# A gated expert block with an int8 FFN: the bias added on the chip for every tile, and plain scatters

### Which function is being tuned?

```python
# expert of a token: min(clip(id, 0, 24999) // 6250, 3); Wg = Wu = Wd = ctx
x = x + tanh(g_xattn[0]) * expert(layernorm(x))      # silu(h Wg) * (h Wu), then Wd
h = layernorm(x)
x_q, w_q = int8(h / row_scale(h)), int8(weight / row_scale(weight))
y = (x_q @ w_q.T) * x_scale * w_scale + bias
out = x + tanh(g_ffn[0]) * y
```

### What does the change do?

GpSimd adds bias_row to every tile into one of three buffers x1b, at the end of a step; GpSimd's sum reads that buffer in place of xg; all scatters are plain; the four fills of out are gone. In VectorE's loop the load of a tile number moves from the end of the step to just behind the gated product.

```diff
@@ -181,7 +181,6 @@
         ctx_in = [sem(f"ctx_in{n}") for n in range(E + 1)]
         gathered = [sem(f"gathered{t}") for t in range(T)]
         scattered = [sem(f"scattered{b}") for b in range(4)]
-        biased_out = sem("biased_out")
         x_turned = [sem(f"x_turned{b}") for b in range(4)]
         a_turned = [[sem(f"a_turned{b}_{part}") for part in range(2)] for b in range(4)]
         consts = sem("consts")
@@ -218,8 +217,6 @@
 
         BY_DVE, BY_DVE_LAST = 4, T - 4
 
-        BIAS_STEPS = range(3, 7)
-
         BY_DMA = 6
 
         def normed_at(s):
@@ -275,13 +272,6 @@
             sp.dma_start(bias_in[:, :], ffn_bias.rearrange("(a d) -> a d", a=1).to_broadcast([P, D]))\
               .then_inc(ffn_in, 16)
             for s in range(J):
-                if s == BIAS_STEPS[0]:
-                    sp.wait_ge(bias_ready, 1)
-                if s in BIAS_STEPS:
-                    n = s - BIAS_STEPS[0]
-                    parts = T // len(BIAS_STEPS)
-                    sp.dma_start(out_rows.rearrange("(t p) d -> p t d", p=P)[:, n * parts:(n + 1) * parts, :],
-                                 bias_row[:, :].unsqueeze(1).to_broadcast([P, parts, D])).then_inc(biased_out, 16)
                 for t in normed_at(s - 1):
                     if t >= BY_DMA:
                         sp.wait_ge(R["xln"], t - BY_DMA + 1)
@@ -363,7 +353,13 @@
 
             def biased(i):
                 gp.wait_ge(R["x1"], i + E + (i == L))
-                after(gp, o_dve, i - 2 - BY_DVE_LAST)
+                if i == 0:
+                    gp.wait_ge(bias_ready, 1)
+
+                if i - 3 < BY_DVE_LAST:
+                    after(gp, R["o"], i - 2)
+                else:
+                    gp.wait_ge(o_dve, i - 2 - BY_DVE_LAST)
                 gp.tensor_tensor(x1b[i % 3], xg[:, i, :], bias_row[:, :], ALU.add).then_inc(R["x1b"], 1)
 
             def rounded(i):
@@ -379,20 +375,17 @@
             def summed(i):
                 gp.wait_ge(R["yt"], i + 1)
                 after(gp, scattered[i % 4], 16 * (i // 4))
-                gp.tensor_tensor(o_[i % 4], yt[i % 2], xg[:, i, :], ALU.add).then_inc(R["o"], 1)
+                gp.wait_ge(R["x1b"], i + 1)
+                gp.tensor_tensor(o_[i % 4], yt[i % 2], x1b[i % 3], ALU.add).then_inc(R["o"], 1)
 
             def scatter(i):
                 rows = bass.IndirectOffsetOnAxis(ap=row_of[:, i:i + 1], axis=0)
-                if i == 0:
-                    gp.wait_ge(biased_out, 16 * len(BIAS_STEPS))
                 if i < BY_DVE_LAST:
                     gp.wait_ge(R["o"], i + 1)
-                    gp.indirect_dma_start(out_rows, rows, o_[i % 4], None, bounds_check=N - 1,
-                                          compute_op=ALU.add).then_inc(scattered[i % 4], 16)
                 else:
                     gp.wait_ge(o_dve, i - BY_DVE_LAST + 1)
-                    gp.indirect_dma_start(out_rows, rows, o_[i % 4], None, bounds_check=N - 1,
-                                          oob_is_err=False).then_inc(scattered[i % 4], 16)
+                gp.indirect_dma_start(out_rows, rows, o_[i % 4], None, bounds_check=N - 1,
+                                      oob_is_err=False).then_inc(scattered[i % 4], 16)
 
             def ffn_scaled():
                 for c in range(K):
@@ -405,8 +398,6 @@
                                      ALU.mult, ALU.add).then_inc(ffn_rounded, 1)
 
             for s in range(J):
-                if BY_DVE_LAST <= s - 5 < T:
-                    biased(s - 5)
                 if s == 0:
                     x_rstd(3)
                     x_norm(3)
@@ -424,6 +415,8 @@
                     rounded(s - 5)
                 if 0 <= s - 7:
                     scatter(s - 7)
+                if 0 <= s - 5 < T:
+                    biased(s - 5)
                 if s == 3:
                     ffn_scaled()
             scatter(L - 3)
@@ -1157,7 +1150,7 @@
 
             def summed(i):
                 dve.wait_ge(R["yt"], i + 1 + (i == L))
-                dve.wait_ge(R["x1b"], i - BY_DVE_LAST + 1)
+                dve.wait_ge(R["x1b"], i + 1)
                 dve.wait_ge(scattered[i % 4], 16 * (i // 4))
                 dve.tensor_tensor(o_[i % 4], yt[i % 2], x1b[i % 3], ALU.add).then_inc(o_dve, 1)
 
@@ -1207,14 +1200,14 @@
                     unit_low(7)
                 if s == 0:
                     masks()
+                if 0 < s:
+                    tile[s - 1] = load_tile(s - 1)
                 if s == 3:
                     ffn_steps()
                 if 0 <= s - 6 < T:
                     second_scaled(s - 6)
                 if s in A_DMA:
                     a_low(s)
-                if 0 < s:
-                    tile[s - 1] = load_tile(s - 1)
 
             summed(L - 3)
             a_low(J - 1)
```

### What did one profiled run look like?

How to read it: one execution, slowest core, us unless ns; L and a number is a source line. 1 busy time by engine, 2 the same in 40 slices (tenths; PEclk the granted TensorE clock), 3 DMA queues, 4 the chain that set the end, 5 groups by cost and what they waited for, 6 DMA issues and landing times.

```text
span 158.2 us, 2979 instructions
## 1 busy us (share of the span) xinstructions
PE 145.2 (92%) x796; PEld 77.0 (49%) x796; DVE 121.7 (77%) x262; ACT 101.9 (64%) x205; POOL 111.5 (70%) x139
## 2 busy tenths in 40 slices
PE   6898799999998999999999999999999999999900
PEld 2486485755354554444444444444444444476400
DVE  4849899895757929788898898888768768799920
ACT  6937899599935896978868767653654544534300
POOL 7055866778769433379999999958659589888640
PEclk9968999999999999999999999999999999999985
DMA  4997868764991894428796887786664764715040
GB/s 159 350 311 205 302 165 297 202 203 125 322 354 43 307 243 125 87 66 113 134 156 86 149 117 123 132 125 124 82 88 80 99 81 77 112 10 123 4 175 24
DMA packets 32303, 24.05 MB, mean 152 GB/s; under 512 B 24736, under 2 KB 24736, under 8 KB 32288
## 3 DMA queue, kind: packets, MB, share of 16 engines
q1 hardware_dynamic: 28816, 15.47, 37.5%
q0 software_dynamic: 3328, 8.39, 27.3%
q10 hardware_dynamic: 144, 0.01, 0.1%
HBM read 9.71 MB, written 8.39 MB: 114 GB/s over the span
## 4 chain that ended last, share of the span: by engine, by line
PE 69%; DVE 10%; ACT 6%; issue 5%; POOL 3%; DMA 2%; DVEq 1%; ACTq 0%; POOLq 0%
PE ps_ya L732 9%; PE ps_h L707 9%; PE ps_ya L737 9%; PE ps_h L709 9%; PE ps_h L708 9%; PE ps_ya L733 9%; PE ps_ya L779 7%; DMA xg<-in_x_dram,row_of 2%; PE ps_q L766 2%; PE ps_x L626 2%; POOL out_dram L394 2%; DVE ffn_max L1166 1%; ACT unread L480 1%; PE ps_u L654 1%; PE ps_h L674 1%
## 5 line engine op out<-in xcount | busy, mean ns | idle before, releaser
L707 PE MATMUL ps_h<-wt,x_t 128*128 (+1 forms) x76 | 28.8, 379 | 0.7 <-DVE x_t L994 0.7
L708 PE MATMUL ps_h<-wt,x_t 128*128 (+1 forms) x76 | 28.8, 379 | 0.0
L709 PE MATMUL ps_h<-wt,x_t 128*128 (+1 forms) x76 | 28.8, 379 | 0.0
L732 PE MATMUL ps_ya<-wt,a_t 128*128 (+1 forms) x72 | 27.3, 379 | 1.1 <-DVE a_t L1137 1.1
L733 PE MATMUL ps_ya<-wt,a_t 128*128 (+1 forms) x72 | 27.3, 379 | 0.0
L390 POOL DMA_INDIRECT out_dram<-ctx_sb,row_of x12 | 22.0, 1830 | 2.3 <-issue 2.3
L329 POOL DMA_INDIRECT xg<-in_x_dram,row_of x16 | 16.0, 1002 | 9.5 <-DVE row_of L937 5.7
L1081 DVE SCALAR_TENSOR_TENSOR xg<-ps_ya,y_coef,xg 128x512 f32 (+1 forms) x18 | 13.5, 750 | 11.7 <-PE ps_ya L737 9.9
L528 ACT ACTIVATE ctx_sb<-xg,mv 128x512 f32<-128x512 f32 x16 | 11.5, 721 | 11.4 <-DVE mv L1097 9.6
L737 PE MATMUL ps_ya<-wt,a_t 128*128 (+1 forms) x72 | 18.7, 379 | 0.0
L377 POOL TENSOR_TENSOR rs<-ve,half 128x1 f32<-128x1 f32 x16 | 8.9, 558 | 12.7 <-ACT ve L532 12.7
(11 more groups left out here) (179 smaller groups left out, 308.0 us busy)
## 6 DMA issues: line engine op xcount, KB each, us to landing
out_dram<-bias_row SPq DMA_DIRECT2D x4, 1024.0 KB, 5.5
ctx_sb<-in_ctx_dram SPq DMA_DIRECT2D x3, 1024.0 KB, 7.9
ctx_sb<-in_ctx_dram SPq DMA_DIRECT2D x2, 512.0 KB, 3.9
ffn_sb<-in_L_ffn_weight_dram SPq DMA_DIRECT2D x1, 1024.0 KB, 5.8
a_t<-a_nat SPq DMA_TRANSPOSE x24, 3.8
xg<-in_x_dram,row_of POOLq DMA_INDIRECT x16, 3.8
bias_in<-in_L_ffn_bias_dram SPq DMA_DIRECT2D x1, 256.0 KB, 7.9
out_dram<-ctx_sb,row_of POOLq DMA_INDIRECT x16, 5.5
```

Source lines behind the costliest of these rows:

```text
L707: pe.matmul(to, x_hi, hi, start=(k == 0), stop=False)
L708: pe.matmul(to, x_lo, hi, start=False, stop=False)
L709: mm = pe.matmul(to, x_hi, lo, start=False, stop=(k == K - 1))
L732: pe.matmul(ps_y, a_hi, w_at(e0, 0, k, 0, D), start=(k == 0), stop=False)
```

### What were the times without the change?

| | before |
|---|---|
| time, median of 3 runs (lowest, highest) | 161.99 us (159.78, 162.42) |
| profiled execution: its time, its span | 160.27 us, 158.2 us |
| TensorE (PE) busy | 145.2 us (92%) |
| VectorE (DVE) busy | 121.7 us (77%) |
| ScalarE (ACT) busy | 101.9 us (64%) |
| GpSimd (POOL) busy | 111.5 us (70%) |
| HBM read, written | 9.71 MB, 8.39 MB |

### What did the forecast say?

TensorE was taken to bound the kernel, with GpSimd as full in the steps that normalize x. 162.0 us plus 2.0 (stall) less 1.0 (load) less 0.3 (fills) gave 162.7 us, between 160.0 and 165.6.

### Faster or slower?

The edit cost 2.3% of the run time.

| | before | after |
|---|---|---|
| time, median of 5 runs (lowest, highest) | 161.36 us (159.78, 162.42) | 164.61 us (164.50, 164.98) |
| profiled execution: its time, its span | 160.27 us, 158.2 us | 164.61 us, 162.9 us |

The changed kernel is slower: ratio 1.0233, 95% interval 1.0191 to 1.0275. The ratio is worked out over the fast executions alone and so need not be the quotient of the two medians. Whether the loss is over 2% the interval leaves open. The profiled execution of before is one of its faster ones, so the two spans lie 4.7 us apart and the medians 3.25 us.

What follows compares the result with a forecast made beforehand.

Steps and rivals of the forecast that it cites:

- the main term: Steps that both scatter and normalize: GpSimd's added work lags, stalling TensorE about 2 us, which nothing gives back.
- GpSimd is full in the steps that normalize x: Steps normalizing x: GpSimd as full as TensorE, its rsqrts 6.27 us apart with hardly a gap.
- Net occupancy: GpSimd, per tile: bias addition adds 1.35 us, plain scatter saves 0.82 us (1.83 to 1.01), a gain of 0.53 us.
- A step of 6.8 us: GpSimd's steps that both scatter and normalize, five in a row: about 6.8 us each against 6.27 us.
- 2.0 us of TensorE stall: TensorE, turning GpSimd's rounded tile: five steps lag 2.65 us, 0.6 us of lag is free, about 2 us stall.
- The load of the tile number behind the gated product gains 1.0 us: VectorE's load, 1.26 us on the chain behind the FFN maximum, overlaps the gated product instead: 1 us gained.
- The missing fills gain 0.3 us more: DMA queues lose the 4 MB fill; TensorE's waits for transposes are only 0.7 us, so 0.3 us gained.
- The other side: Faster-kernel case: GpSimd's waits near 98.44 us vanish under load, only gains remain, 160.5 us; faster by over 2%: 0.09.

### Why was the prediction right, and where it was not?

The forecast was 162.7 us (160.0 to 165.6), 0.7 us above the kernel before, and most likely within 2% of it. The kernel took 164.61 us against 161.36 us, 3.25 us more. The sign held, and so did the path of the loss, a full GpSimd that TensorE waits for. The size of the main term did not hold: the change in time was about five times the forecast one, and the time lay in the range because that was wide. Whether it is within 2% the interval of the ratio, 1.0191 to 1.0275, leaves open.

The main cause of the slower time is the twelve bias additions on GpSimd in steps where it had no time left. Without them, all else as changed, the kernel took 159.44 us: they cost 5.17 us, or 4.80 us between two kernels that were measured side by side. TensorE waited for GpSimd's rounded tile in the five steps that both scatter and normalize x, and its steps between 71 and 113 us, 6.27 us before, were 7.31 us at their longest.

- **GpSimd is full in the steps that normalize x, so added work lengthens the step.** Right. The trace after shows GpSimd without a gap, and TensorE waiting for its rounded tile.
- **Net occupancy: 1.35 us for an addition, less 0.82 us for a plain scatter, 0.53 us a step.** The sum was nearly right: the addition took 1.23 us from start to start, the scatter fell by 0.71 us, 0.52 us together. But the scatter's part was priced from unlike rows: the accumulating ones of 1.83 us begin with VectorE's subtraction into a_nat still running for about 0.36 us, the four plain ones of 1.01 us in the tail have no such subtraction beside them. Where a plain one begins like that it takes 1.30 us, so accumulating itself costs 0.53 us; the rest of the fall came because that subtraction had moved on to stretch the rounding instead.
- **A step of 6.8 us.** This is the step that failed: it was 7.31 us. The missing 0.52 us is a net of times in which GpSimd and VectorE shut each other out: the rounding and the rsqrt of x grew by 0.45 and 0.41 us, the normalization shrank by 0.33 us. The additions put GpSimd's SBUF reads where VectorE subtracts one SBUF tile from another, and later steps shift so that the sum and rounding meet the second subtraction. With a GpSimd iota of nearly the same length that reads no SBUF in the additions' place, the step was 6.78 us, VectorE's subtraction took 0.73 us instead of 1.97 us, the GpSimd rsqrt behind it 0.58 us instead of 1.04 us, and the kernel 162.04 us. That its step equals the forecast 6.8 us is in part luck: in it the rounding is still stretched, while scatter and normalization no longer are. The Trainium skill, "SBUF — State Buffer", section "Who interferes with whom", says that a VectorE instruction with two SBUF inputs contends with a GpSimd instruction that reads SBUF and not with one that only writes it; the two traces agree, 1.97 us beside the addition and 0.73 us beside the iota.
- **Of it, 2.0 us of TensorE stall (five steps, less 0.6 us of slack).** Mis-sized: 5.14 us by the starts of the turnings, six steps of which one grew by 0.76 us, four by 1.04 us and one by 0.22 us. GpSimd's five steps fell behind by 5.65 us and not by 2.65 us; the slack took 0.73 us of that, about as reckoned, and the step behind the five added 0.22 us. With the iota in the additions' place, and so without the collision on the addition, GpSimd fell 3.11 us behind and TensorE lost 2.6 us. So 2.5 us of the mis-sizing is that collision; the rest is that GpSimd's first two steps grew by 0.81 and 0.76 us even with the iota, and that TensorE's step behind the five grew by 0.22 us.
- **The load of the tile number behind the gated product gains 1.0 us.** Right for the early part when the load moves alone, 0.93 us, though the kernel as a whole gained 0.61 us (160.18 us against 160.79 us), as two later steps grew by 0.34 us together. **The missing fills gain 0.3 us more, from the transposes.** Wrong in its reason: with the load back at its old place and the fills gone, the early part was as short. The long load, 1.42 us against a median of 0.305 us, was long while the fills ran. The two parts remove the same wait, 0.93 us once. The transposes' waits, 0.38 and 0.34 us before, end at 82.9 and 101.7 us, over 20 us behind the last fill; they are gone where the scatters are plain and the fills are out. With the load moved and no additions, plain scatters and missing fills gained 0.74 us together (159.44 us against 160.18 us); which of the two did it was not isolated.
- **The other side: GpSimd's stretched normalization would shrink under load, so it keeps pace.** The normalization did shrink, from 1.10 to 0.77 us, but VectorE's two subtractions stretched the rsqrt of x and the rounding instead, by 0.41 and 0.45 us.

The sum with the measured terms: 161.4 us, 5.1 us for the additions by the starts of the turnings, 1.4 to 1.7 us less for the rest (the kernel without additions is 159.44 us against 160.79 us, ratio 0.9896), is 164.8 to 165.2 us, 0.2 to 0.6 us above the 164.61 us measured. What of those 1.4 to 1.7 us goes beyond the early 0.93 us stays open, as the interval of that ratio (0.9838 to 0.9954) is wider than the rest. How much of the step the second subtraction costs, between sum and rounding, was read from the traces and not isolated.

### What carries over to other kernels?

Before work goes to a second engine, list what is in flight on the other at that moment and ask whether they can run side by side. Here work of nearly the additions' length that reads nothing from SBUF cost TensorE 2.6 us, and the additions, which read it, 5.1 us. When an instruction takes 1.5 to 3 times its usual time, look at where it ends: behind the end of one on the other engine, by about its own usual length, points to a wait for it. And an engine's share of the whole span hides a full stage: GpSimd was busy 70% of the span before, but 9.61 of the 10 us from 90 to 100 us.

### What did the runs show of the hardware?

- A GpSimd iota of 128x1280 fp16 (1.22 us) and a VectorE subtraction of two SBUF tiles ran side by side (0.73 us); a GpSimd addition from SBUF (1.27 us) and the same subtraction did not (1.97 us).
- A load of one register of VectorE from a tile in SBUF takes 0.30 us in the median and 1.42 us while 2 MB of stores to HBM from SyncE's queue are in flight; without those stores the longest of 17 was 0.55 us. That the stores cause it is read from these runs, which all point the same way.
- Two rows of one engine can overlap: the accumulating scatter's row is 1.83 us but the next instruction's begins 1.37 us after its start, and then shows 1.09 us for 0.57 us of work (its length in the kernel without the additions). Start-to-start times with what follows add up; the means of rows alone do not.
- A plain indirect scatter of 128 rows is 1.06 to 1.09 us on GpSimd in these steps with no subtraction of two SBUF tiles under way on VectorE as it begins, 1.30 us with 0.36 us of one left, and 1.56 us with 0.59 us left: it reads as though it, too, waited for the subtraction's end. An accumulating one with 0.36 us left is 1.83 us. This is read from rows of several runs; no run was made to isolate it.
